# Four graph layers: 64 tiles of the first edge stage gathered in the setup, the raw features of the third loaded one group sooner, and the setup in another order

### What is the reference?

```python
# layer 0: every edge's message uses its 7 raw features
msg = norm * relu((x @ W + b)[src] + edge_attr_7 @ We + be)
x = layernorm(x + segment_sum(msg, dst) + relu(x @ W + b + root_emb) / degs)
# layer 1: eight relations, mean of each relation's messages at a node
for r in range(8):
    out += mean_over_dst((x @ weight[r])[src] of the edges with edge_type == r)
x = layernorm(x + out + bias)
# layer 2
x = layernorm(x + segment_sum((x * cj)[src], dst) * ci)
# layer 3: 64 raw features and a weight for each edge
ef = (relu(edge_attr_64 @ We1 + be1) @ We2 + be2) * sigmoid(ts @ Wt + bt)
msg = relu(concat([x[src], ef]) @ Wn1 + bn1) @ Wn2 + bn2
x = layernorm(x + segment_sum(msg, dst) + x)
```

### What was edited?

The test of the order comes first; the loads of the constants and the work on them now share one block with the copies of the edge lists. In the index stage the source rows are turned into columns early, POOL gathers the first 64 tiles of layer 0 into a buffer of their own while the other engines go on, and the inverse counts are summed with other operations (the layout of `is_rel` changes too). The first edge stage reads these 64 tiles from that buffer, so POOL starts there with tile 64. In the third edge stage SyncE loads the raw features of group g+1 where it loaded those of group g.

```diff
+EARLY = 8
...
-def walk(e, step, drain=0, unroll=UN, last=1):
+def walk(e, step, drain=0, unroll=UN, last=1, first=0, early=0):
 
     turns = -(-T // unroll)
     left = T - (turns - 1) * unroll
-    for i in (0, 1):
+    for i in range(first, early + 2):
         for k in range(unroll):
             step(Tile(i, k, unroll))
-    with e.Fori(2, turns - last) as i:
+    with e.Fori(early + 2, turns - last) as i:
         for k in range(unroll):
...
-    def next_layer(self):
-        self.base = [b + 16 * u for b, u in zip(self.base, self.uses)]
+    def next_layer(self, skipped=0):
+        self.base = [b + 16 * (u - skipped) for b, u in zip(self.base, self.uses)]
...
+                dve.memset(one[:, :], 1.0)
...
-                pe.matmul(p_flag[0:1, 0:1], worst[:, :], c.ones[:, 0:1], start=True, stop=True).then_inc(voted, 1)
+                pe.matmul(p_flag[0:1, 0:1], worst[:, :], one[:, :], start=True, stop=True).then_inc(voted, 1)
...
             def _(sp):
                 sp.wait_ge(padded, 3)
                 for dst, src in loads:
-                    sp.dma_start(dst, src).then_inc(loaded, 16)
-                sp.wait_ge(loaded, 16 * len(loads))
...
+                    sp.dma_start(dst, src).then_inc(const_in, 16)
+                unsorted = sp.value_load(c.falls[0:1, 0:1], min_val=0, max_val=P)
...
+                with sp.Else():
+                    for name in LISTS:
+                        sp.dma_start(S[name], A[name]).then_inc(small_in, 16)
+                    sp.dma_start(S["raw7"], A["raw7"]).then_inc(small_in, 16)
+                    sp.wait_ge(small_in, 16 * (len(LISTS) + 1))
+                sp.wait_ge(const_in, 16 * len(loads))
...
+                dve.wait_ge(const_in, 16 * len(loads))
                 dve.reciprocal(c.inv_deg[:, :], c.inv_deg[:, :])
...
+def index_stage(nc, c, A, raw64_in, x_rows):
...
+                dve.wait_ge(ld_lists, 48)
+                dve.tensor_copy(lists[:, 2, :, :], lists_i[:, 1, :, :])
+                link(dve.tensor_copy(lists[:, 1, :, :], lists_i[:, 0, :, :]), "lists")
...
+                dve.wait_ge(turned, 1)
+                dve.tensor_copy(c.norm[:, :], p_cols[0][:, :]).then_inc(taken, 1)
+                dve.wait_ge(turned, 2)
+                link(dve.tensor_copy(c.src[:, :], p_cols[1][:, :]))
+                dve.tensor_scalar(where[:, 0, :], c.src[:, :], 9, 9, ALU.arith_shift_right, ALU.logical_shift_left)
+                dve.tensor_scalar(where[:, 1, :], c.src[:, :], P - 1, 2, ALU.bitwise_and, ALU.logical_shift_left)
+                link(dve.tensor_scalar(where[:, 2, :], c.src[:, :], 7, QUAD - 1, ALU.arith_shift_right,
+                                       ALU.bitwise_and))
+                link(dve.tensor_tensor(where[:, 1, :], where[:, 1, :], where[:, 2, :], ALU.add))
+                link(dve.tensor_tensor(c.src[:, :], where[:, 0, :], where[:, 1, :], ALU.add))
+                dve.nop().then_inc(taken, 1)
+                dve.nop().then_inc(src_ready, 1)
+                dve.wait_ge(turned, 3)
+                for r in range(REL):
+                    ins = dve.tensor_scalar(c.is_rel[:, r, :], p_cols[0][:, :], float(r), None, ALU.is_equal)
+                ins.then_inc(taken, 1)
...
-                        dve.tensor_tensor_scan(run[:, r, way], seg, masks[:, r, way], 0.0, ALU.mult, ALU.add)
+                        dve.tensor_tensor_scan(runs[side][:, r, way], seg, masks[:, r, way], 0.0, ALU.mult, ALU.add)
...
-                    link(dve.tensor_tensor(tmp[:, :, :], through[:, None, :].to_broadcast([P, REL, T]),
-                                           carryC[:, :, None].to_broadcast([P, REL, T]), ALU.mult))
-                    link(dve.tensor_tensor(tmp[:, :, :], tmp[:, :, :], run[:, :, :], ALU.add))
-                    link(dve.tensor_tensor(tmp[:, :, :], tmp[:, :, :], masks[:, :, :], ALU.mult))
-                    link(dve.tensor_reduce(total[:, side, :], tmp[:, :, :].rearrange("p r t -> p t r"), AXX, ALU.add))
-                link(dve.scalar_tensor_tensor(total[:, 0, :], total[:, 0, :], -1.0, total[:, 1, :], ALU.add, ALU.add))
+                    for r in range(REL):
+                        last = dve.scalar_tensor_tensor(runs[side][:, r, :], through[:, :], carryC[:, r:r + 1],
+                                                        runs[side][:, r, :], ALU.mult, ALU.add)
+                    link(last)
+                link(dve.tensor_tensor(run[:, :, :], run[:, :, :], back[:, :, :], ALU.add))
+                link(dve.tensor_tensor(run[:, :, :], run[:, :, :], masks[:, :, :], ALU.mult))
+                for n in (4, 2, 1):
+                    link(dve.tensor_tensor(run[:, 0:n, :], run[:, 0:n, :], run[:, n:2 * n, :], ALU.add))
+                link(dve.tensor_scalar(total[:, 0, :], run[:, 0, :], -1.0, None, ALU.add))
                 link(dve.reciprocal(total[:, 1, :], total[:, 0, :]), "inv")
...
+            @block.gpsimd
+            def _(pool):
+                pool.wait_ge(src_ready, 1)
+                pool.sem_inc(passed, 1)
+                for t in range(EARLY * UN):
+                    pool.indirect_dma_start(c.early[:, t, :], None, x_rows,
+                                            bass.IndirectOffsetOnAxis(ap=c.src[:, t:t + 1], axis=0))\
+                        .then_inc(c.early_in[t // UN], 16)
+
             @block.tensor
             def _(pe):
                 pe.wait_ge(v, marks["run"])
                 pe.matmul(p_small[:, 0:1], c.upper[:, :], rank[:, T - 1:T], start=True, stop=True).then_inc(pe_s, 1)
+
+                def turn_list(j):
+                    if j == 3:
+                        pe.wait_ge(ld_lin, 48)
+                    if j >= 2:
+                        pe.wait_ge(taken, j - 1)
+                    for b in range(4):
+                        ins = pe.transpose(p_cols[j % 2][:, b * BLK:b * BLK + BLK], lists[:, j, b, :],
+                                           c.ident[0:BLK, 0:BLK])
+                    ins.then_inc(turned, 1)
+
+                pe.wait_ge(v, marks["lists"])
+                for j in range(3):
+                    turn_list(j)
...
+        early = EARLY if layer == 0 else 0
+
+        def rows_of(t):
+            if isinstance(t.i, int) and t.n < early * UN:
+                return c.early[:, t.n, :]
+            return gathered[:, t.slot, :]
+
+        def wait_rows(e, t):
+            if isinstance(t.i, int) and t.n < early * UN:
+                e.wait_ge(c.early_in[t.n // UN], 16 * UN)
+            else:
+                e.wait_ge(got[t.slot], got.base[t.slot] + 16 * (t.round - early) + 16)
 
         with nc.Block() as block:
             def copy_indices(e, copy, t):
@@ -793,7 +813,7 @@
                 if not t.real:
...
-                    wait(e, got[j], got.base[j] + 16 * t.round)
+                    wait(e, got[j], got.base[j] + 16 * (t.round - early))
                 copy(idx[:, t.slot:t.slot + HALF], c.src[:, bass.ds(t.n, HALF)]).then_inc(indexed, 1)
...
                     if t.k % HALF == 0:
-                        pool.wait_ge(indexed, t.group + 1)
+                        pool.wait_ge(indexed, t.group + 1 - early * UN // HALF)
 
                     read = {0: copied, 2: summed}.get(layer, turned)
-                    wait(pool, read, t.n + 1 - UN)
+                    if not isinstance(t.i, int) or t.i > early:
+                        wait(pool, read, t.n + 1 - UN)
                     pool.sem_inc(passed, 1)
                     pool.indirect_dma_start(gathered[:, t.slot, :], None, rows_in,
                                             bass.IndirectOffsetOnAxis(ap=idx[:, t.slot:t.slot + 1], axis=0))\
                         .then_inc(got[t.slot], 16)
                     if layer == 1 and t.k % HALF == HALF - 1:
                         copy_indices(pool, pool.tensor_copy, t.back(-1))
-                walk(pool, step)
+                walk(pool, step, first=early, early=early)
...
-                        act.copy(c.src_scale[:, t.col()], gathered[:, t.slot, D:D + 1]).then_inc(copied, 1)
+                        act.copy(c.src_scale[:, t.col()], rows_of(t)[:, D:D + 1]).then_inc(copied, 1)
...
-                                             scale=c.is_rel[:, bass.ds(t.n, 1), r])
+                                             scale=c.is_rel[:, r, t.col()])
...
-                    copy_indices(act, act.copy, Tile(0, 0))
-                    copy_indices(act, act.copy, Tile(0, HALF))
+                    copy_indices(act, act.copy, Tile(early, 0))
+                    copy_indices(act, act.copy, Tile(early, HALF))
 
                     def step(t):
                         copy_turned(t)
-                        if t.k % HALF == HALF - 1:
+                        if t.k % HALF == HALF - 1 and (not isinstance(t.i, int) or t.i >= early):
                             copy_indices(act, act.copy, t.back(-1 - HALF))
-                    walk(act, step)
+                    walk(act, step, early=early)
...
```

(149 more changed lines are left out.)

### What does the profiler show before the change?

How to read it: one execution, slowest core, us unless ns; L and a number is a source line. 1 busy time by engine, 2 the same in 40 slices (tenths; PEclk the granted TensorE clock), 3 DMA queues, 4 the chain that set the end, 5 groups by cost and what they waited for, 6 DMA issues and landing times. The chain is left out here.

```text
span 4004.5 us, 110493 instructions
## 1 busy us (share of the span) xinstructions
PE 3411.0 (85%) x19003; PEld 2474.7 (62%) x19155; DVE 3014.4 (75%) x12217; ACT 2063.7 (52%) x6178; POOL 1931.5 (48%) x2461
## 2 busy tenths in 40 slices
PE   1299998999799999999887788888666599999898
PEld 1288887988655555555555454455455488888554
DVE  5898987888799999999877534333599845554898
ACT  0033333777677777777665533333355522222566
POOL 0177775222344444444333466666433277776333
PEclk9999999999999999999999999999755599999999
DMA  5155555777422222222298655544588645554887
GB/s 192 27 112 110 111 110 116 213 213 212 139 58 57 57 57 57 57 57 57 73 283 267 214 162 163 158 153 153 183 239 238 207 142 157 156 157 148 250 277 249
DMA packets 506617, 604.83 MB, mean 151 GB/s; under 512 B 84996, under 2 KB 342156, under 8 KB 506208
## 3 DMA queue, kind: packets, MB, share of 16 engines
q0 software_dynamic: 94080, 233.17, 23.1%
q1 hardware_dynamic: 341894, 242.30, 20.0%
q10 hardware_dynamic: 70560, 128.48, 9.2%
HBM read 370.66 MB, written 248.60 MB: 155 GB/s over the span
## 5 line engine op out<-in xcount | busy, mean ns | idle before, releaser
L1219 POOL DMA_INDIRECT group_gathered<-rows,group_idx x784 | 744.0, 949 | 354.4 <-issue 216.3
L998 PE MATMUL edge_p_z<-w,edge_xT 128*128 128x512 f32 x1568 | 747.7, 599 | 0.0
L1096 DVE SCALAR_TENSOR_TENSOR edge_pick<-edge_p_z,is_rel,edge_pick 128x128 f32<-128x128 f32 x2352 | 642.4, 344 | 23.6 <-issue 13.3
L813 POOL DMA_INDIRECT edge_gathered<-rows,edge_idx x392 | 375.2, 957 | 489.3 <-PE edge_p_T L976 469.5
L1687 PE MATMUL node_p_y<-node_sumrows,node_place 128*128 128x128 f32 x2352 | 439.9, 341 | 198.6 <-DVE node_place L1725 123.1
L1687 PEld LDWEIGHTS node_p_y<-node_sumrows,node_place 128*128 128x128 f32 x2352 | 372.5, 238 | 381.1 <-issue 186.1
L1021 PEld LDWEIGHTS edge_p_sum<-edge_msg,edge_one_hot 128*128 128x128 f32 x3136 | 439.1, 191 | 194.4 <-issue 89.0
L813 POOL DMA_INDIRECT edge_gathered<-in_x_aug,edge_idx x392 | 371.8, 949 | 298.2 <-ACT edge_idx L797 194.0
L1021 PE MATMUL edge_p_sum<-edge_msg,edge_one_hot 128*128 128x132 f32 (+1 forms) x3136 | 480.2, 276 | 2.4 <-DVE edge_acc L1123 2.4
L998 PEld LDWEIGHTS edge_p_z<-w,edge_xT 128*128 128x128 f32 x1568 | 258.1, 190 | 207.0 <-DVE edge_pick L1096 174.2
L1619 ACT ACTIVATE node_out<-node_y,node_shift,node_rstd 128x128 f32<-128x128 f32 x784 | 322.6, 482 | 58.2 <-DVE node_shift L1796 56.7
(11 more groups left out here) (237 smaller groups left out, 7444.2 us busy)
## 6 DMA issues: line engine op xcount, KB each, us to landing
rows<-node_out ACTq DMA_DIRECT2D x294, 256.0 KB, 3.1
node_x<-rows POOLq DMA_DIRECT2D x294, 256.0 KB, 4.0
tight<-group_out SPq DMA_DIRECT2D x196, 256.0 KB
node_sumrows<-tight SPq DMA_DIRECT2D x588, 64.0 KB, 3.5
sums<-edge_out SPq DMA_DIRECT2D x392, 66.0 KB
node_x<-in_x_aug POOLq DMA_DIRECT2D x98, 264.0 KB, 3.1
sums<-edge_out SPq DMA_DIRECT2D x392, 64.0 KB
features_at<-group_ef SPq DMA_DIRECT2D x98, 256.0 KB
```

The costliest lines, as they stand in the source:

```text
L813: pool.indirect_dma_start(gathered[:, t.slot, :], None, rows_in, bass.IndirectOffsetOnAxis(ap=idx[:, t.slot:t.slot + 1], axis=0))\
L998: ins = pe.matmul(p_z[t.b][:, rels, :], x, c.w1[:, rels, :], start=True, stop=True)
L1096: dve.scalar_tensor_tensor(pick[:, r % 2, j, :], p_z[j][:, r, :], c.is_rel[:, bass.ds(t.n, 1), r], pick[:, r % 2, j, :], ALU.mult, ALU.add ...
L1219: pool.indirect_dma_start(gathered[:, g.b, k, :], None, rows_in, bass.IndirectOffsetOnAxis(ap=idx[:, g.slot, k:k + 1], axis=0))\
```

### How long did it take before?

| | value |
|---|---|
| median of three runs | 4004.23 us |
| profiled execution's own time | 4006.47 us |
| its span | 4004.5 us |
| PE busy | 3411.0 us (85%) |
| DVE busy | 3014.4 us (75%) |
| ACT busy | 2063.7 us (52%) |
| POOL busy | 1931.5 us (48%) |

### Faster or slower?

Run time went down by 2.7%.

The changed kernel takes 3889.97 us (median of four runs, 3885.32 to 3892.0); the kernel before, run beside it, 3998.86 us. The ratio is 0.9734 with a 95% interval of 0.9694 to 0.9774. The profiled execution took 3892.0 us, with a span of 3890.4 us.

The account below looks back on a forecast made before the run. Limits: POOL's gathers in the third edge stage, gather cadence close to TensorE's pace in the first, one DVE and DMA chain in the setup. 4004 - 72 - 13 - 28 = 3891 us, range 3845 to 3940 us.

Parts of the forecast that it names:

- 72 us from the third edge stage: Third edge stage: the 1.02 us a group wait for raw features vanishes, 5.8 us a group becomes 5.1, over 98 groups.
- 13 from the first: First edge stage: 4 us from the start, about 4 from 64 tiles at TensorE's pace, up to 8 from gathers ahead.
- 28 from the setup: Setup: overlapped constants about 13 us, shorter count operations about 14, dense `is_rel` about 2; taken as 28 us.
- The start: First edge stage: with 64 tiles already present, its start saves 4 us.
- TensorE's own limit is about 1.19 us a tile: First edge stage: from TensorE busy 94% at 1.27 us a tile; 64 tiles at its pace save about 4 us.
- the 8 gathers that POOL makes ahead shorten the rest by up to 8 us: First edge stage, after the 64 early tiles: POOL's 8 gathers made ahead save up to 8 us.
- the 0.1 us of friction: Third edge stage: a little friction on top of POOL's 5.0 us a group, making 5.1 us.
- The earlier start: Setup: overlapping the constants with the list copies should save about 13 us.
- the shorter arithmetic: Setup: sixteen short operations, two passes and a small tree replace two reductions and six passes, about 14 us; dense `is_rel` about 2.
- my case for no gain: Wait moves to gathered rows at 5.8 us a group; early gathers take 2 us each, setup until about 178; about 3995 us.
- the danger: Setup: early gathers collide with the large `raw64` copy, take 2 us each and hold the setup's barrier until about 178 us.
- Nothing in the other stages changes: All stages but the setup and the first and third edge stages: no change in time, no term in the sum.

### Why was the prediction right, and where its terms were not?

I had forecast 3891 us, as 72 us from the third edge stage, 13 from the first and 28 from the setup; 3889.97 us were measured. That the two differ by 1 us only is luck. In the two traces the third edge stage gave 75.7 us, the first 12.9, the setup 22.8 and all the rest 2.7: what the setup fell short of came back elsewhere. And the forecast started from 4004 us, where the kernel before took 3998.86 us beside the changed one, so the gain between the medians was 108.9 us and not 113.

**Main cause: the raw features one group ahead.** I had said that TensorE's wait for them, 1.02 us a group, would vanish, and that POOL's four gathers of 0.95 + 0.30 us would then hold the stage at 5.0 us, 5.1 with friction. It went from 5.8 to 5.0 us a group and became 75.7 us shorter. Per group, 1.02 us of waiting for raw features went, TensorE's busy time fell from 4.78 to 4.55 us, and 0.45 us of other waits, nearly all for gathered rows, came in: POOL had become the limit. Added alone to the kernel before, this part gave 75.7 us (3921.6 against 3997.3 us); taken away from the changed kernel, it cost 73.5 us (3963.5 against 3890.0 us), and TensorE's wait came back. That POOL is the new limit was shown too: with two of a group's four gathers replaced by plain loads, which POOL issues in 0.60 us, the stage went at 4.3 us a group with TensorE busy all the time. In the size of this term, the 0.1 us of friction was too much: the groups came 5.01 us apart. The sum was also slightly off as written, since 98 groups x (5.81 - 5.1) us are 70 us and not 72.

**First edge stage: the sum was right by two misses.** It got 12.9 us shorter, and 13.3 us longer again without the early gathers, against 13 forecast. The start saved 3.9 us, as forecast (4): ACT's first copy of a turned tile came 1.5 us after the stage had begun to clear its buffer, where it was 5.4 us. But the step "TensorE's own limit is about 1.19 us a tile", taken from its busy share of 94%, was wrong: with rows ready it did a tile in 1.07 us. So the 64 early tiles gave 10.4 us beyond the start, not 4: ACT read tile 64 at 73.3 us after the stage's clearing of its buffer, where it was 87.6. And the step "the 8 gathers that POOL makes ahead shorten the rest by up to 8 us" gave nothing: from that reading to the last tile's it took 415.8 us, where it was 414.1. These rows of the timeline after the change show it (ACT reads tile 64, then tile 67, copies the indices, and POOL issues its 9th gather, that of tile 72):

```profile
226.10 0.19 ACT L909 COPY src_scale<-edge_gathered 128x1 f32<-128x1 f32 x1
...
229.87 0.19 ACT L909 COPY src_scale<-edge_gathered 128x1 f32<-128x1 f32 x1
229.97 0.19 ACT L817 COPY edge_idx<-src_cols 128x4 int32<-128x4 int32 x1
...
230.99 0.94 POOL L834 DMA_INDIRECT edge_gathered<-in_x_aug,edge_idx  x1 [66.50 <-ACT edge_idx L817]
```

POOL idled for 66.50 us: its ring was full until tile 64 had been read at 226.3 us, and then it had to wait for ACT's copy of the indices, which comes only after tile 67. The gather of tile 72 began 78.2 us after the stage's clearing of its buffer; before the change it was 92.8 us. These 14.6 us are all that the early rows bring; from there both kernels go at POOL's pace, 1.27 us a gather after and 1.26 before, which gave about 2 us back.

**Setup: 22.8 us, not 28.** The earlier start came as forecast (12.9 us for 13), the shorter arithmetic nearly so: the passes for the inverse counts take 19.3 us of DVE in place of 32.7, `is_rel` 3.9 in place of 5.8. Together they are 28.2 us. What failed is the step that added such terms as if the chain were DVE alone. Before, DVE converted the lists and made the norm and source columns while three other lists went through DRAM and back, and TensorE could read the first of these right behind that work (timeline before the change):

```profile
145.10 0.35 SPq L685 DMA_DIRECT2D lin<-total  x1
...
146.51 0.43 DVE L595 CAST lists<-lists_i 98x512 f32<-98x512 int32 x1
...
151.57 5.77 DVE L609 TENSOR_SCALAR is_rel<-p_cols 128x392 f32<-128x392 f32 x8
151.77 0.62 PEld L724 LDWEIGHTS p_cols<-ident,lists 98*128 98x128 f32 x4 [2.18 <-DMA lists<-lin]
```

`is_rel` came only when the lists were there. All of this work was moved ahead, and the round trip came to light: DVE waits 6.95 us for it, where the longest wait near it had been 1.08 us. With `is_rel` moved back into this wait, the stretch from the index stage's first load to the first edge stage took 119.5 us in place of 122.0.

**The early gathers took longer than forecast, and it cost nothing.** I had them end near 130 us, at 1.25 us each. They ended at 142 us, at 1.16 + 0.30 us each in the mean (not the 2 us of my case for no gain) and up to 3.16 us for one. The copy of the raw features, which I had named as the danger, was not what slowed their issue most. It ran from 45.5 to 88.7 us, and of the 26 gathers up to 83 us none took over 1.15 us. Of the 13 us by which all of them exceeded 0.95 us apiece, 11 fell to the 25 gathers between 83 and 125 us, beside DVE's long operations on two tensors. The two longest show it (timeline after the change):

```profile
113.27 3.42 DVE L592 TENSOR_TENSOR run<-run,back 128x3136 f32<-128x3136 f32 x1
114.35 3.16 POOL L689 DMA_INDIRECT early_rows<-in_x_aug,src_cols  x1 [0.31 <-issue]
116.72 3.42 DVE L593 TENSOR_TENSOR run<-run,masks 128x3136 f32<-128x3136 f32 x1
117.81 3.15 POOL L689 DMA_INDIRECT early_rows<-in_x_aug,src_cols  x1 [0.30 <-issue]
```

Both ended 0.8 us after the operation beside them. The index work ended at 151.3 us, so the gathers stayed hidden; without them the first edge stage began at 152.5 us in place of 152.8.

**"Nothing in the other stages changes" is true of the code, not of the times.** The second node stage was 8.3 us shorter and the last 7.0 us longer. These two nearly cancel, and no run here was made to explain them.

### What carries over to other kernels?

Where an engine's queue is in order, a load stands behind every store that waits for results; ask which group's results, and load one group sooner if a buffer is free by then. Price what the stage becomes by the next engine's cadence, gaps between its instructions included: 4 x (0.95 + 0.30) us gave the 5.0 us that were measured. When work is moved out of a chain, look for what it was covering: a round trip through DRAM that was free before may be the next wait. And a busy share is no measure of an engine's own pace: a stretch in which its inputs lie ready is.

### What did the runs show of the hardware that I had not expected?

- The clock of TensorE was part of the price of the wait. In the third edge stage the granted clock was 0.94 in the mean before (2300 to 2800 us), between the two levels of 2.4 GHz (1.00) and 1.2 GHz (0.50). It was 0.95 with the load put back, and 1.00 in all five kernels with the load ahead. One of the drops before the change stood at 0.50 from 2395 to 2398 us; TensorE had waited 2.50 us for raw features until 2393.64. The two groups of matmuls on the raw features, the first right behind the waits, took 633 and 668 ns in the mean before and 592 after; that is 0.23 us a group, about all that TensorE's busy time fell by. The Trainium skill, in "TensorE: Matmul & The Clock Gate", section "HAM oscillation — how this bites in real kernels", tells of a kernel whose waits for a DMA in every step bring the lower clock back each time; the traces here agree in that the drops went away together with the wait.
- POOL pays by the instruction for a gather: 0.94 us busy and 0.30 us to the next, for 128 rows, and about 0.60 us for a plain load of the same bytes, with no pause ahead of it (1.4 us in 162 loads). The Trainium skill, in "DMA: Bandwidth & Descriptors", section "SWDGE vs HWDGE vs iDMA", says that DMAs issued from GpSimd have their descriptors computed by software on it; the trace agrees in that POOL was the limit at a DMA share of 0.58.
- A large copy delayed the landing of gathers, and DVE's operations their issue. Those issued up to 83 us, with the DMA share at 0.98 from 49 to 89 us, kept POOL busy for 0.94 to 1.15 us and landed 12.3 to 31.4 us later. From 90 us on they landed within 4.8 us, but took 1.42 to 1.51 us beside DVE's scans over two tensors, and 3.15 and 3.16 us beside its operations of 3.42 us, at a DMA share of 0.11. With `is_rel` moved back, the two gathers at the same place took 3.02 and 3.16 us. Beside DVE's reciprocal of 2.60 us, which reads one tensor, they took 0.94 and 0.95 us. No run was made to test this by itself.
- A stage with unchanged code is not constant. The second node stage took 285.7 and 278.6 us in the two kernels with the old setup and 270.5 to 277.4 in the five with the new one; the stretch to the end took 311.1 and 313.2 us against 317.9 to 319.1. Whether layout in memory or something else does this is open.
